# A four-layer graph network on one core: set-up work in the memory of later tiles, loads beside it, and a gather two rounds later

## The edit

The set-up's tensors become slices of `acc` from tile 8 on, so that `acc` and the weights exist before the set-up. `base_row` shares its place with `lane_hot`, which is no longer read when it is written. SyncE issues the eight weight slices and the first eight tiles of `x` within the set-up; ScalarE and VectorE split the slices there, VectorE two at a time after each of its last four groups of one-hot tensors. In the "exp" stage, the gather for step j is issued in GpSimd's round j - 4, and before in round j - 6.

```diff
+                used = [X_AHEAD * D]
+                def cut(shape, dt, at=None):
...
+                    first = used[0] if at is None else at
+                    used[0] = max(used[0], first + size)
+                    a = acc[0:shape[0], first:first + size]
...
-                lane_hot = sb("lane_hot", [P, 2, 4 * G, P], f16, local)
-                tile_hot = sb("tile_hot", [P, 2, N_CHUNKS, N_TILES], f16, local)
+                shared = used[0]
+                lane_hot = cut([P, 2, 4 * G, P], f16)
+                base_row = cut([1, N_CHUNKS * N_TILES], f32, shared)
+                tile_hot = cut([P, 2, N_CHUNKS, N_TILES], f16)
...
                 @block.sync
+                    for n in range(4 * len(stages[0].first_jobs)):
+                        load_slice(sp, stages[0], stages[0].first_jobs, n)
+                    for t in range(X_AHEAD):
+                        load_x(sp, stages[0], t)
                     sp.wait_ge(based.handle, 1)
...
+                @block.scalar
+                def _(act):
+                    for n in range(4 * len(stages[0].first_jobs)):
+                        high_slice(act, stages[0], stages[0].first_jobs, n)
...
                         last.then_inc(hot.handle, 1)
+                        if g >= 4:
+                            for n in (2 * (g - 4), 2 * (g - 4) + 1):
+                                low_slice(dve, stages[0], stages[0].first_jobs, n)
...
-        prepare()
...
-            if mode == "first":
-                for t in range(8):
-                    load_x(t)
-            if mode == "first":
-                for m in range(4 * len(st.first_jobs)):
-                    load_slice(sp, st, st.first_jobs, m)
...
-                staggered(N_TILES, [(-EARLY, gather_late), (1, norm), (S + 1, spread), (T, clear)], EARLY)
+                staggered(N_TILES, [(-4, gather_late), (1, norm), (S + 1, spread), (T, clear)], EARLY)
...
+        prepare()
         layers()
```

More of the change, by code:

```diff
@@ L1 @@
+import math
 import concourse.bass as bass
@@ L22 @@
 TAIL = 5
+X_AHEAD = 8
 LATE = N_STEPS - N_CHUNKS
@@ L242, in prepare @@
             with ExitStack() as local:
[L243 to L250, removed]
@@ L251, in prepare @@
-                lane = sb("lane", [P, 2, N_CHUNKS], f32, local)
-                tile = sb("tile", [P, 2, N_CHUNKS], f32, local)
-                lane_hot = sb("lane_hot", [P, 2, 4 * G, P], f16, local)
-                tile_hot = sb("tile_hot", [P, 2, N_CHUNKS, N_TILES], f16, local)
[L255 to L267, removed]
@@ L268, in prepare @@
-                place_f = sb("place_f", [P, N_CHUNKS], f32, local)
+                used = [X_AHEAD * D]
+                def cut(shape, dt, at=None):
+                    n = math.prod(shape[1:])
+                    size = n if dt in (f32, i32) else n // 2 + n % 2
+                    first = used[0] if at is None else at
+                    used[0] = max(used[0], first + size)
+                    a = acc[0:shape[0], first:first + size]
+                    a = (a if dt == f32 else a.bitcast(dt))[:, 0:n]
+                    dims = "abcd"[:len(shape) - 1]
+                    return a if len(dims) == 1 else a.rearrange(f"p ({' '.join(dims)}) -> p {' '.join(dims)}",
+                                                                 **{d: k for d, k in zip(dims, shape[1:])})
@@ new lines, in prepare @@
+                below = cut([P, P], f32)
+                below16 = cut([P, P], f16)
+                slide = cut([P, 2 * HALF - 1], f16)
+                tile_row = cut([P, N_TILES], f32)
+                rows = cut([HALF, 2, 2, P], i32)
+                cols = cut([P, 2, N_CHUNKS], i32)
+                vals = cut([P, 2, N_CHUNKS], i32)
+                part = cut([P, 2, N_CHUNKS], i32)
+                lane = cut([P, 2, N_CHUNKS], f32)
+                tile = cut([P, 2, N_CHUNKS], f32)
+                shared = used[0]
@@ new lines, in prepare @@
+                lane_hot = cut([P, 2, 4 * G, P], f16)
+                base_row = cut([1, N_CHUNKS * N_TILES], f32, shared)
+                tile_hot = cut([P, 2, N_CHUNKS, N_TILES], f16)
+                total = cut([P, 2, N_TILES], f32)
+                by_chunk = cut([HALF, 2, N_TILES], f32)
+                base = cut([HALF, 2, N_TILES], f32)
+                count = cut([P, 2], f32)
+                cuts = cut([P, 2], i32)
+                cuts_f = cut([P, 2], f32)
+                row_sum = cut([P, 2, N_TILES], f32)
@@ L269, in prepare @@
+                scan = cut([P, 2, N_TILES], f32)
+                first = cut([P, N_TILES], f32)
+                ends = cut([P, N_TILES], f32)
+                empty = cut([P, N_TILES], f32)
+                weighed = cut([P, 2, GROUP, N_TILES], f32)
+                place_f = cut([P, N_CHUNKS], f32)
                 hot = signal("hot")
@@ L592, in load_slice, with load_x @@
             sp.dma_start(raw[:, n % 2], w[m % 4 * P:(m % 4 + 1) * P, :]).then_inc(sem[f"raw_in{n % 2}"], 16)
+        def load_x(sp, st, t):
+            if t >= X_AHEAD:
+                sp.wait_ge(*st.slot("xin", t - X_AHEAD, X_AHEAD))
+            sp.dma_start(tile(t), x[rows(t), :]).then_inc(sem[f"xin{t % X_AHEAD}"], 16)
         def high_slice(act, st, jobs, m, before=0):
@@ L655, in dense_sp @@
             x_keep = {"log": X1, "exp": X2}.get(mode)
[L657 to L660, removed]
             def load_rest(t):
@@ L756, in dense_sp @@
             if mode == "first":
-                steps += [(-8, load_x), (T + 1, put_turned), (O + 1, put_z), (T + 2, reset), (T + 2, turn_ahead)]
+                steps += [(-X_AHEAD, lambda t: load_x(sp, st, t)), (T + 1, put_turned), (O + 1, put_z), (T + 2, reset), (T + 2, turn_ahead)]
             elif mode == "relu":
@@ L934, in first_weights @@
                         high_slice(act, st, st.first_jobs, m)
-            if mode == "first":
-                for m in range(4 * len(st.first_jobs)):
-                    high_slice(act, st, st.first_jobs, m)
             def clear(t):
@@ L977, in statistics @@
                 if mode == "first":
-                    dve.wait_ge(*st.slot("xin", t, 8))
+                    dve.wait_ge(*st.slot("xin", t, X_AHEAD))
                 else:
@@ L1091, in dense_dve @@
             if mode == "first":
-                for m in range(4 * len(st.first_jobs)):
-                    low_slice(dve, st, st.first_jobs, m)
-            if mode == "first":
                 steps = [(S + 2, shift), (S, statistics), (O, out_low), (S, aggregate), (T, low)]
```

## What the kernel has to compute

```python
x = x + L0(relu(layernorm(x)))   # three layers: h @ W_self + mean(h[src] by dst) @ W_neigh + b, relu between
x = x + L1(relu(layernorm(x)))   # logmap0, @ W.T + b, mean(h[src] by dst), expmap0
x = x + L2(relu(layernorm(x)))   # h @ wc + mean((h @ wn)[dst] by src) + bias
x = x + L3(relu(layernorm(x)))   # attention over edges: softmax by dst of att . leaky_relu(x_l[src] + x_r[dst]), elu
```

## Where the time went without the edit

| | |
|---|---|
| median of three runs | 4453.21 us |
| the profiled execution's own time | 4453.22 us |
| its span | 4451.1 us |
| TensorE busy | 3973.3 us (89%) |
| VectorE busy | 2937.0 us (66%) |
| ScalarE busy | 2390.9 us (54%) |
| GpSimd busy | 2482.9 us (56%) |
| granted TensorE clock, mean | 0.925 of full speed |

### Profiler output for the unedited kernel

One profiled execution on the slowest core, in us unless ns is written; L12 is line 12 of the kernel. 1 busy time (PEld: TensorE's weight loads), 2 busy tenths in 40 slices (PEclk: granted clock), 3 DMA queues, 4 the chain that ended last, 5 costly groups with the idle time before them and its releaser, 6 DMA issues. The chain is left out here.

```text
span 4451.1 us, 65045 instructions
## 1 busy us (share of the span) xinstructions
PE 3973.3 (89%) x18443; PEld 1934.2 (43%) x18443; DVE 2937.0 (66%) x4935; ACT 2390.9 (54%) x5748; POOL 2482.9 (56%) x2401
## 2 busy tenths in 40 slices
PE   4699999999999999989967687899899979998698
PEld 3244444554445544434411233444354538666332
DVE  8565677446775457767655777677677756777577
ACT  0155566555663346657755666566434433555499
POOL 0000677765770047755477545477688867777232
PEclk6599999999999999999955799999999986999799
DMA  0398666766667776679854778766655547888598
GB/s 5 117 318 297 213 203 199 173 175 198 204 200 236 262 225 203 197 232 308 264 147 135 225 255 260 231 205 195 184 189 186 188 156 214 269 273 266 204 359 308
DMA packets 492101, 965.59 MB, mean 217 GB/s; under 512 B 98638, under 2 KB 101070, under 8 KB 491747
## 3 DMA queue, kind: packets, MB, share of 16 engines
q1 hardware_dynamic: 358772, 645.06, 43.8%
q0 software_dynamic: 132976, 316.38, 25.2%
HBM read 706.13 MB, written 358.38 MB: 239 GB/s over the span
## 5 line engine op out<-in xcount | busy, mean ns | idle before, releaser
L609 PE MATMUL psum<-w_out,ring 128*128 128x512 f16 x5760 | 1345.5, 384 | 106.5 <-DVE ring L1037 103.3
L1249 POOL DMA_INDIRECT ring<-Z,index_d x799 | 799.6, 1001 | 592.7 <-DMA Z<-ring 317.3
L609 PE MATMUL psum<-w_own,room 128*128 128x512 f16 x3840 | 995.7, 381 | 22.4 <-DMA room<-HT 21.0
L1305 DVE SCALAR_TENSOR_TENSOR acc<-psum,inverse_d,acc 128x512 f32 x956 | 716.1, 749 | 323.6 <-PE psum L1268 186.6
L609 PEld LDWEIGHTS psum<-w_out,ring 128*128 128x128 f16 x5760 | 553.7, 99 | 731.1 <-DVE ring L1037 138.6
L1283 ACT ACTIVATE sel_ring<-square,ones 128x128 f16<-128x128 f16 x1195 | 478.2, 400 | 544.7 <-PE psum L1268 542.9
L897 ACT ACTIVATE ring<-psum 128x512 f16<-128x512 f32 x480 | 286.3, 597 | 865.5 <-PE psum L793 833.7
L609 PEld LDWEIGHTS psum<-w_own,room 128*128 128x128 f16 x3840 | 374.2, 98 | 492.5 <-DMA room<-HT 45.8
L1267 PE MATMUL psum<-ring,sel_ring 128*128 128x512 f16 x1038 | 409.4, 394 | 74.1 <-issue 37.0
L1268 PE MATMUL psum<-ring,sel_ring 128*128 128x512 f16 x1038 | 411.9, 397 | 0.0
L1276 ACT ACTIVATE square<-lane_row,minus_d 128x128 f16<-128x128 f32 x956 | 382.1, 400 | 32.7 <-PE psum L1268 5.1
(11 more groups left out here) (272 smaller groups left out, 6225.1 us busy)
## 6 DMA issues: line engine op xcount, KB each, us to landing
HT<-ring SPq DMA_DIRECT2D x320, 256.0 KB, 3.9
Z<-ring SPq DMA_DIRECT2D x320, 256.0 KB, 4.0
room<-HT SPq DMA_DIRECT2D x320, 256.0 KB
AGG_A<-sums SPq DMA_DIRECT2D x160, 264.0 KB, 4.1
acc<-in_L_gnn_bs SPq DMA_DIRECT2D x160, 256.0 KB, 4.6
X<-acc SPq DMA_DIRECT2D x160, 256.0 KB, 4.3
room<-X SPq DMA_DIRECT2D x160, 256.0 KB, 3.3
acc<-in_x SPq DMA_DIRECT2D x80, 256.0 KB, 5.5
```

The lines of the kernel that those rows point to most:

```text
L609: ins = nc.tensor.matmul(bank_[:], left[:, a, k, :], w[:, b, k, :], start=(k, a, b) == PARTS[0], stop=(k, a, b) == PARTS[-1])
L1249: pool.indirect_dma_start(out=step_rows(st, i), out_offset=None, in_=Z_LAST if st.order is order_s else Z, in_offset=bass.IndirectOffsetOn ...
L1305: dve.scalar_tensor_tensor(its, banks[bank + i % 4][:], st.order["inverse"][:, bass.ds(t, 1)], its, ALU.mult, ALU.add).then_inc(sem["added ...
```

## Timing with the edit

The kernel now needs 1.4% less time.

The changed kernel takes 4391.78 us (three runs, 4379.5 to 4397.53) against 4453.21 us: a ratio of 0.9855, 95% interval 0.9821 to 0.9889. The profiled execution took 4391.78 us, with a span of 4389.8 us. The gain of 61 us is half again the 40 us that were forecast.

A forecast was written before the change was run, and what follows sets the result against it. Both places of the change were taken to lie on the path that sets the end, each stage waiting for the one before. About 18 us at the start plus about 22 us in "exp" gave about 40 us: 4413 us, between 4398 and 4432.

The forecast's parts named there:

- the start: Before the first statistics: the 24.2 us gap shrinks to under 1 us, less 5.5 us for VectorE's split; about 18 us gained.
- the second term: "exp" stage: later gathers let the roots come in time; half to two thirds of VectorE's 42.6 us wait gained, about 22 us.
- the clock: "exp" stage: a steadier clock, 0.91 in some stretches and 1.00 in others, may add a little; no size given.
- The halving: "exp" stage: only half to two thirds of 42.6 us counted, as TensorE is busy 32.5 of 40 us and store waits stay.
- the late landing: Gathers landing late make each of 79 steps wait 1 us, outweighing the start's 18 us: about 4514 us; chance of slower 0.03.

## Looking back

### Why the prediction was right in kind and wrong in size

**The main cause.** Of the 61 us, 43.9 us come from one stage and 20.1 us from the start, less small losses. In the stage that sums the last steps while it normalizes tiles, GpSimd's queue is in order: a gather waited there for the sum that TensorE makes in the same round, and the square roots and reciprocal roots stood behind it. VectorE needed a reciprocal root once in four tiles and waited 42.6 us in 16 waits. One of them, in the kernel before: the gather, the square root (L1133) and the reciprocal root (L1126) in GpSimd's queue, then VectorE, then TensorE's next products:

```profile
2609.89 1.02 POOL L1249 DMA_INDIRECT w_own<-Z,index_d  x1 [2.31 <-PE psum L1268]
2610.94 1.05 POOL L1133 TENSOR_TENSOR small<-small,half 128x4 f32<-128x4 f32 x1
...
2612.29 1.02 POOL L1126 TENSOR_TENSOR small<-small,neg_half 128x4 f32<-128x4 f32 x1
...
2613.35 0.56 DVE L996 SCALAR_TENSOR_TENSOR small<-mv,small 128x4 f32<-128x4 f32 x1 [2.67 <-POOL small L1126]
...
2616.41 2.76 PE L609 MATMUL psum<-w_out,ring 128*128 128x512 f16 x12 [2.78 <-DVE ring L1037]
```

With the gathers two rounds later that wait is gone and the stage, from its first square to its last, takes 294.4 us instead of 338.3 us. The roots and not the gathers matter: with the gathers left where they were and only the roots put ahead of them in each round, the stage takes 293.5 us and the kernel 4392.13 us, 0.9845 of the time before (the change: 0.9855).

**Right: the start.** The forecast was 18 us: a gap of 24.2 us between the set-up's last operation and the first statistics shrinks to under 1 us, less 5.5 us for splitting the weights in VectorE's busy loop. The first statistics came 20.1 us earlier. The gap is now 0.5 us, and the split cost 3.6 us and not 5.5: a pair of slices takes 1.2 us from start to start, and the last of the four pairs lies in a wait for TensorE that was there before. The forecast did not see that wait. (The set-up's end itself differs by 1.5 us between the two traces that have the old set-up.) With the changed set-up alone the kernel ran at 0.9956 of the time before (0.9939 to 0.9972), 19 us.

**Wrong: the size of the second term.** The prediction named the right wait, then let only "half to two thirds" of its 42.6 us come through, 22 us, because TensorE was "already busy for 32.5 of 40 us", and put no price on the clock, which "may add a little". The stage became 43.9 us shorter, 21.9 us more than that. TensorE's idle time in the stage fell by 30.9 us, where 22 were forecast, and its busy time by 13.0 us, where nothing was. The first miss is 8.9 us, the second 13.0 us: the larger part is the clock that the sum left out.

The wait for the root and the length of the stage go together in all six kernels:

| kernel | VectorE's wait for the root | the stage |
|---|---|---|
| before | 42.6 us | 338.3 us |
| changed set-up alone | 40.1 us | 334.2 us |
| change, with the old wait put back ahead of the roots | 11.7 us | 306.6 us |
| gathers as before, roots ahead of them | 2.1 us | 293.5 us |
| the change | none | 294.4 us |
| later gathers alone | none | 293.1 us |

Against the change, the stage is 43.9 us longer for 42.6 us of this wait, 39.8 us for 40.1 us, 12.2 us for 11.7 us. In these runs one microsecond of the wait is about one of the stage, but by two ways: TensorE's idle time is 30.9, 28.5 and 9.2 us longer, its busy time 13.0, 11.3 and 3.0 us. About a quarter of the wait thus did not show as idle time of TensorE; longer busy time, at a lower granted clock, made up for it. The halving had no ground in the rows: TensorE was idle for 77.6 us of the stage, and 59.6 us of that was waiting for VectorE's turned rows, more than the 42.6 us that could go.

TensorE's busy time was no floor either. The same 1178 matmuls were busy for 260.74 us before and for 247.76 us after, as the granted clock of the stage rose from 0.90 to 0.93. The Trainium skill's page "Perfetto Trace Analysis", in "Identifying the Most-Contended Engine", calls matmul busy time no good measure of the distance to the roofline, because pipelined matmuls look smaller in a trace. This case adds a reason of its own: 13.0 of the 43.9 us came out of that busy time as the clock rose.

Two more readings limit this. ScalarE, too, waited for the square roots in GpSimd's queue, 13.2 us before and 2.5 us after. With the old wait put back it waited 10.6 us again, and the stage grew by 12.2 us, which VectorE's 11.7 us account for; so ScalarE's share seems small, though no run parts the two. And not every microsecond of VectorE counts: with the roots put ahead of the gathers its operations were busy 13.3 us longer than in the change (258.75 and 245.45 us), and the stage was no longer, while its waits for ScalarE's output fell from 24.8 to 9.2 us.

**Held unlikely, and it did not come: the late landing.** The prediction's way to a slower kernel was that a gather issued two rounds later lands too late, at 1 us for each of 79 steps. In the changed kernel TensorE's matmuls waited for gathered rows twice, 3.6 us in all, both at the stage's beginning. Another 8.7 us of idle time before the sums, also in its first 33 us, have no cause that the profile shows; but all idle time before those matmuls is 16.9 us, and was 17.0 us before.

**What stays open.** 3.9 of the 20.1 us won at the start were lost again before this stage, in stages whose code is the same. From the first statistics to the first square of a sum, the two kernels with the old set-up took 2262.0 and 2259.6 us, and the four with the changed one 2265.8 to 2268.7 us. So the loss goes with the changed set-up; no run says why. Open too is why the old wait, put back ahead of the roots, brought only 11.7 us of VectorE's 42.6 us back.

### What to carry to other kernels

Read what stands behind a wait in an engine's queue, not only who waits: with the roots moved ahead GpSimd still waited 94.3 us and the stage was as short as with the change, so what had cost the time was that the roots, 2.3 us of work once in four tiles, came late behind a waiting gather. If such a wait can't be shortened, put the small work that others need ahead of it; that was worth as much as moving the waiting gather. And before a wait is discounted because TensorE is busy, look at what its idle time consists of, and price the clock: a TensorE that was 81% busy was here no reason to halve the wait, since its idle time was mostly waiting for the engine that was held up, and its busy time shrank as well.

### What the runs showed of the hardware that was not expected

Removing a wait on VectorE also went with a higher TensorE clock: the granted clock of the stage was 0.90 and 0.91 in the two kernels that had the wait, 0.92 with the old wait put back in part, and 0.93 in the three without it or with 2.1 us of it. In one such wait before, TensorE sat idle for 2.78 us between a sum and its next products. The stage's products, 762 matmuls that the trace kept in either kernel, took 404 ns each before and 386 ns after:

```profile
L609 PE MATMUL psum<-w_out,ring 128*128 128x512 f16 x762 | 190.7, 404 | 60.1 <-DVE ring L1037 59.6
```

```profile
L643 PE MATMUL psum<-w_out,ring 128*128 128x512 f16 x762 | 179.7, 386 | 28.9 <-DVE ring L1057 28.7
```

The single matmul takes 379 ns in the median and 634 ns at the most in both kernels; what changed is how many were slow. Counted in the traces, 73 of the 762 took over 500 ns before and 20 after, which fits the lower of the two levels, 1.2 instead of 2.4 GHz; 53 of them at 255 ns more are 13.5 us, about the 13.0 us of busy time. The Trainium skill's page "TensorE: Matmul & The Clock Gate" says in "The HAM clock gate" that the lower level is the default and activity lifts it. The trace agrees: 31 us less idle went with a granted clock of 0.93 instead of 0.90.

The transfers bore the denser stage: the DMA engines' share rose from 0.76 to 0.87 and the rate from 248 to 285 GB/s, while ScalarE's waits for stores of turned rows hardly changed (24.6 us before, 26.5 us after). The stores took a little longer to land, 4.7 us in the median after and 4.3 us before.
